# A recurrent layer between two expert layers: key rows in groups that begin with four steps, and three residual sums moved to TensorE and ScalarE

## The edit

The groups of keys and queries are now 4, 12, 16, 16 and 16 steps, so there are two more placements per tile. The accumulator of an expert pass no longer starts from a product with zeros: it starts from twice the input of the tile, so that ScalarE's copy of it, times one half, is the residual sum, for x1 and the output at once (256 columns). The cell's output is summed with x1 in PSUM by a third matmul, and ScalarE copies it. The three sums of VectorE are gone. The routing and the inputs of the cell have new slots, and the gates of the first two expert pairs of a pass are spread by TensorE later than their up products.

```diff
-GRP = 16
-NGRP = STEPS // GRP
+STARTS = (0, 4, 16, 32, 48, STEPS)
+NGRP = len(STARTS) - 1
...
+def gates_later(p, e):
+    return 1 < p <= TILES and e < 2
+def later_gates_at(e):
+    return 85 + 4 * e
...
-def output_at(p):
+def sums_after(p):
     if p == TILES:
-        return TILES, 45
+        return TILES, 22
     if p == TILES + 1:
-        return TILES, 2 * STEPS - 1
-    return p, OUT_AT if p < TILES + 2 else 2 * STEPS - 1
+        return TILES, STEPS - 1
+    return p, SUMS_AFTER
...
-STATS, AGGR, EPS = (22, 33), (25, 34), 37
-XN, BIASED, MAX, REPLACE, CHOSEN, PICKED = (41, 42), 50, (53, 54), (57, 58), 61, 62
-TOTAL, SCALED, INVERSE, WEIGHTS = 65, 66, 69, (70, 73)
+STATS, AGGR, EPS = (18, 30), (22, 33), 34
+XN, BIASED, MAX, REPLACE, CHOSEN, PICKED = (38, 42), 50, (54, 57), (58, 62), 65, 66
+TOTAL, SCALED, INVERSE, WEIGHTS = 69, 70, 73, (74, 78)
-ROUTE_PE, ROUTE_ACT = (42, 44, 73), (44, 48, 76)
+ROUTE_PE, ROUTE_ACT = (42, 44, 78), (44, 48, 80)
...
-CELL_SILU, CELL_PRODUCT, CELL_MATMUL, CELL_SUM = (92, 24), (98, 26), 26, 30
-X1_AT, OUT_AT = 86, 87
-INPUTS_DVE = (88, 89, 90, 94, 102, 105, 106, 107)
+CELL_SILU, CELL_PRODUCT, CELL_MATMUL, CELL_SUM = (92, 24), (98, 26), 26, 28
+SUMS_AFTER = 42
+INPUTS_DVE = (87, 89, 90, 94, 102, 105, 106, 110)
-INPUTS_ACT = (95, 97, 101, 104, 112, 116, 117, 120)
-PLACE_V = {GRP * r + GRP - 6 + 2 * b: (r + 1, b) for r in range(NGRP - 1) for b in range(B)}
+INPUTS_ACT = (95, 97, 101, 104, 108, 112, 116, 120)
+PLACE_V = {2: ((1, 0), (1, 1))} | {STARTS[r] - 6 + 2 * b: ((r, b),) for r in range(2, NGRP) for b in range(B)}
...
# TensorE
+    ins = pe.matmul(to[:, cols], WU[:, e, :, :], XT[p % 2][:, both, :], start=True, stop=True)
+    if not gates_later(p, e):
+        ins = spread_gates(p, e)
+    ins.then_inc(up_done, 1)
...
+def later_gates(p, e):
+    pe.wait_ge(ga, (p + 1) * GA)
+    pe.wait_ge(silu_done, p * EC + e + 1)
+    spread_gates(p, e).then_inc(later_gates_done, 1)
...
-    pe.matmul(acc_ps[:, 0:2 * D], IDENT[:], ZERO[:], start=True, stop=False)
+    if p > 0:
+        pe.wait_ge(sums_done, p)
+    else:
+        pe.wait_ge(twice_built, 1)
+    both, cols = us_of(p)[1:]
+    pe.matmul(acc_ps[:, cols], TWICE[:], XX[p % 2][:, both, :], start=True, stop=False)
...
+    pe.matmul(cell_ps[:, 256:384], CO[:, h, :, :], WO[:, h, :], start=(h == 0), stop=False)
+pe.matmul(cell_ps[:, 256:384], IDENT[:], X1OUT[j % 2][:, 0, :], start=False, stop=True).then_inc(y_done, 1)
...
# ScalarE
+def sums(p):
+    us, both, cols = us_of(p)
+    act.wait_ge(down_done, (p + 1) * EC)
+    if p >= 5:
+        act.wait_ge(out_stored[p % 2], 32 * ((p - 3) // 2))
+    act.mul(X1OUT[p % 2][:, both, :], acc_ps[:, cols], 0.5).then_inc(sums_done, 1)
+def cell_sum(j):
+    act.wait_ge(y_done, j + 1)
+    act.copy(XX[(j + 3) % 2][:, 1, :], cell_ps[:, 256:384]).then_inc(x2_done, 1)
...
-    if there(k - 1) and there(k) and t in (STEPS - 3, STEPS - 2):
-        place_v(k, 0, t - (STEPS - 3))
+    if there(k - 1) and there(k) and t == STEPS - 2:
+        for b in range(B):
+            place_v(k, 0, b)
...
# VectorE
-def first_sum(p):
-    dve.wait_ge(down_done, (p + 1) * EC)
-    dve.scalar_tensor_tensor(X1[p % 2][:], acc[0], 0.5, XA[p % 2][:], ALU.mult, ALU.add).then_inc(x1_done, 1)
-def output_sum(p):
-    j = p - 3
-    dve.wait_ge(down_done, (p + 1) * EC)
-    if j > 0:
-        dve.wait_ge(out_stored, 32 * j)
-    dve.scalar_tensor_tensor(OT[:], acc[1], 0.5, X2[j % 2][:], ALU.mult, ALU.add).then_inc(out_ready, 1)
-def cell_sum(j):
-    dve.wait_ge(y_done, j + 1)
-    dve.tensor_tensor(X2[j % 2][:], cell_ps[:, 256:384], X1[j % 2][:], ALU.add).then_inc(x2_done, 1)
```

More of the change, by code:

```diff
@@ L150, in macaron_program @@
         POW = sb("POW", [P, 16])
[L151 to L156, removed]
+        TWICE = sb("TWICE", [P, P])
+        XX = [sb(f"XX{i}", [P, 2, D]) for i in range(2)]
+        X1OUT = [sb(f"X1OUT{i}", [P, 2, D]) for i in range(2)]
         XT = [sb(f"XT{i}", [P, 2, P]) for i in range(2)]
@@ L213, in macaron_program @@
         x_in = [sem("x_in0"), sem("x_in1")]
+        later_gates_done = sem("later_gates_done")
         stats_done = [sem("stats_done0"), sem("stats_done1")]
@@ L217, in macaron_program @@
         up_done, silu_done, gated, down_done = sem("up_done"), sem("silu_done"), sem("gated"), sem("down_done")
-        x1_done, out_ready, out_stored = sem("x1_done"), sem("out_ready"), sem("out_stored")
+        sums_done, twice_built = sem("sums_done"), sem("twice_built")
+        out_stored = [sem("out_stored0"), sem("out_stored1")]
         pd, pp, pt, pa = sem("pd"), sem("pp"), sem("pt"), sem("pa")
@@ L261, in _ @@
                 for b in range(B):
-                    sp.dma_start(XA[i][b * STEPS:(b + 1) * STEPS, :], x[b, i * STEPS:(i + 1) * STEPS, :]).then_inc(x_in[i], 16)
+                    sp.dma_start(XX[i][b * STEPS:(b + 1) * STEPS, 0, :], x[b, i * STEPS:(i + 1) * STEPS, :]).then_inc(x_in[i], 16)
             w_up_rows = w_up.rearrange("(c m) d f -> d c m f", m=2)
@@ L274, in iteration @@
                 if there(k + 2) and there(k):
-                    sp.wait_ge(x1_done, k + 1)
+                    sp.wait_ge(sums_done, k + 1)
                     sp.sem_inc(carried, 1)
                     for b in range(B):
-                        sp.dma_start(XA[k % 2][b * STEPS:(b + 1) * STEPS, :],
+                        sp.dma_start(XX[k % 2][b * STEPS:(b + 1) * STEPS, 0, :],
                                      x[b, bass.ds((k + 2) * STEPS, STEPS), :]).then_inc(x_in[k % 2], 16)
                 if there(k - 3):
-                    sp.wait_ge(out_ready, k - 2)
+                    sp.wait_ge(sums_done, k + 1)
                     sp.sem_inc(carried, 1)
@@ L284, in iteration @@
                         sp.dma_start(out[b, bass.ds((k - 3) * STEPS, STEPS), :],
-                                     OT[b * STEPS:(b + 1) * STEPS, :]).then_inc(out_stored, 16)
+                                     X1OUT[k % 2][b * STEPS:(b + 1) * STEPS, 1, :]).then_inc(out_stored[k % 2], 16)
                 if there(k):
@@ L297, in iteration @@
                         if there(k - 1):
-                            sp.wait_ge(pq_done, (k - 1) * STEPS + GRP * (r + 1))
+                            sp.wait_ge(pq_done, (k - 1) * STEPS + STARTS[r + 1])
                         for rows_dram, dst, arrived, stored in ((key_rows, KB, kb_in[r], k_stored),
@@ L304, in iteration @@
                             for s in range(4):
-                                steps = slice(GRP * r, GRP * r + GRP)
+                                steps = slice(STARTS[r], STARTS[r + 1])
                                 sp.dma_start(dst[N * s:N * s + N, steps, :, :].rearrange("p t g w -> p (t g w)"),
@@ L314, in _ @@
             each_iteration(iteration)
-            sp.wait_ge(out_stored, 32 * TILES)
+            for i in range(2):
+                sp.wait_ge(out_stored[i], 16 * TILES)
         @block.gpsimd
@@ L373, in up @@
                 if e == 0:
-                    pe.wait_ge(ga, (p + 1) * GA)
+                    pe.wait_ge(ga, p * GA + 1 if gates_later(p, e) else (p + 1) * GA)
                     if p == LAST_TILE_PASS:
@@ L384, in up, with spread_gates @@
                 to = up_ps[e % deep(p)]
-                pe.matmul(to[:, cols], WU[:, e, :, :], XT[p % 2][:, both, :], start=True, stop=True)
-                pe.matmul(to[:, 256 + cols.start:256 + cols.stop], SEL[:, 2 * e:2 * e + 2, :],
-                          CT[p % 2][:, both, :], start=True, stop=True).then_inc(up_done, 1)
+                ins = pe.matmul(to[:, cols], WU[:, e, :, :], XT[p % 2][:, both, :], start=True, stop=True)
+                if not gates_later(p, e):
+                    ins = spread_gates(p, e)
+                ins.then_inc(up_done, 1)
+            def spread_gates(p, e):
+                us, both, cols = us_of(p)
+                return pe.matmul(up_ps[e % deep(p)][:, 256 + cols.start:256 + cols.stop], SEL[:, 2 * e:2 * e + 2, :],
+                                 CT[p % 2][:, both, :], start=True, stop=True)
+            def later_gates(p, e):
+                pe.wait_ge(ga, (p + 1) * GA)
+                pe.wait_ge(silu_done, p * EC + e + 1)
+                spread_gates(p, e).then_inc(later_gates_done, 1)
             def shared_up(p):
@@ L442, in cell_output @@
                 for h in range(2):
-                    ins = pe.matmul(cell_ps[:, 256:384], CO[:, h, :, :], WO[:, h, :],
-                                    start=(h == 0), stop=(h == 1))
-                ins.then_inc(y_done, 1)
+                    pe.matmul(cell_ps[:, 256:384], CO[:, h, :, :], WO[:, h, :], start=(h == 0), stop=False)
+                pe.matmul(cell_ps[:, 256:384], IDENT[:], X1OUT[j % 2][:, 0, :], start=False, stop=True).then_inc(y_done, 1)
             def background(k, slot):
@@ L459, in background @@
                                 up(p, e)
+                        for e in range(2):
+                            if gates_later(p, e) and k == p - 1 and slot == later_gates_at(e):
```

(46 more changed lines are left out.)

## The program it belongs to

```python
def layer(x):                                   # x: 2 x 1024 x 128, f32
    x = x + 0.5 * ffn(layernorm(x))             # 64 experts of width 64, top 8, plus a shared one
    x = x + cell(layernorm(x))                  # the recurrence below
    x = x + 0.5 * ffn(layernorm(x))             # same weights as the first ffn
    return x

def step(S, k, v, q, beta):                     # per head: S 32x32; 8 heads, 1024 steps
    kn = k / (norm(k) + 1e-6)
    delta = v - S @ kn
    S = tanh(beta[..., None] * S + delta[..., None] * kn[..., None, :])
    Sq = S @ q
    return S, Sq * silu(Sq)                     # the outputs of all steps times W_out
```

## Baseline

| | before |
|---|---|
| time, median of 3 (range) | 1649.57 us (1649.32 to 1651.54) |
| profiled execution: its own time, its span | 1647.74 us, 1646.0 us |
| VectorE busy | 1551.8 us (94%) |
| ScalarE busy | 1517.2 us (92%) |
| TensorE busy | 1168.8 us (71%) |
| chain that ended last | VectorE 67%, issue 13%, ScalarE 6%, TensorE 5% |
| both engines in 734 to 1118 us (384 us, four tiles) | VectorE 377.50 us, ScalarE 370.70 us |
| one ScalarE copy from PSUM, 128x256 and 128x128 (mean) | 0.354 us, 0.26 us |
| one placement of values by ScalarE (128x32, mean of 128) | 0.237 us |

### Profiler output for the unedited kernel

One profiled execution on the slowest core, in us unless ns is written; L12 is line 12 of the kernel. 1 busy time (PEld: TensorE's weight loads), 2 busy tenths in 40 slices (PEclk: granted clock), 3 DMA queues, 4 the chain that ended last, 5 costly groups with the idle time before them and its releaser, 6 DMA issues.

```text
span 1646.0 us, 39322 instructions
## 1 busy us (share of the span) xinstructions
PE 1168.8 (71%) x7100; PEld 1015.3 (62%) x7100; DVE 1551.8 (94%) x14494; ACT 1517.2 (92%) x7119; POOL 50.3 (3%) x59
## 2 busy tenths in 40 slices
PE   6476677776667777667777766777766777767686
PEld 6365566665556666556666655666655666666576
DVE  4599999999999999999999999999999999999993
ACT  3599999999999999999999999999999999999992
POOL 0000000000000000000000000000000000000000
PEclk9687699999999999999999999999999999996797
DMA  5734518081450907246090633709054270815400
GB/s 128 151 65 98 120 36 183 5 176 41 97 122 21 199 5 159 58 87 132 10 209 6 142 74 69 151 7 196 22 124 94 53 167 3 191 27 120 99 3 3
DMA packets 78827, 150.27 MB, mean 91 GB/s; under 512 B 53040, under 2 KB 62192, under 8 KB 62192
## 3 DMA queue, kind: packets, MB, share of 16 engines
q1 hardware_dynamic: 78576, 147.77, 42.2%
HBM read 142.41 MB, written 5.31 MB: 90 GB/s over the span
## 4 chain that ended last, share of the span: by engine, by line
DVE 67%; issue 13%; ACT 6%; PE 5%; DMA 4%; SPq 4%; POOL 0%; POOLq 0%; DVEq 0%; ACTq 0%
DVE PR L808 16%; DVE UU L820 14%; DVE WT L814 13%; DVE HG L756 8%; DVE PQ L828 7%; DVE DEL L808 5%; DMA QB<-query_rows 3%; SPq L295 2%; ACT QS L566 2%; ACT SR L573 2%; ACT qs_ps L566 1%; SPq L306 1%; PE acc_ps L401 1%; PE up L385 1%; PE up L386 1%
## 5 line engine op out<-in xcount | busy, mean ns | idle before, releaser
L385 PE MATMUL up<-XT,WU 128*128 128x256 f32 (+1 forms) x1152 | 366.9, 402 | 407.4 <-DVE HG L756 401.9
L808 DVE CUSTOM_DVE_ANT_0 PR<-SR,KB 128x33 f32<-128x33 f32 x4096 | 612.7, 186 | 17.8 <-ACT KB L556 7.3
L566 ACT ACTIVATE qs_ps<-SR,BN 128x32 f32<-128x32 f32 x2048 | 575.6, 281 | 9.8
L573 ACT ACTIVATE SR<-UU 128x64 f32<-128x64 f32 x2048 | 515.3, 252 | 39.2 <-DVE UU L820 20.9
L566 ACT ACTIVATE QS<-SR,BN 128x32 f32<-128x32 f32 x2048 | 532.4, 308 | 0.0
L385 PEld LDWEIGHTS up<-XT,WU 128*128 128x128 f32 x1152 | 183.1, 200 | 482.7 <-DVE HG L756 475.6
L814 DVE TENSOR_TENSOR WT<-KB,DEL 128x64 f32<-128x64 f32 x2048 | 439.4, 215 | 8.5 <-issue 0.2
L828 DVE TENSOR_TENSOR PQ<-SR,QB 128x128 f32<-128x128 f32 x1024 | 381.1, 372 | 4.6 <-DMA QB<-query_rows 4.2
L401 PE MATMUL acc_ps<-WD,HG 128*128 128x128 f32 x2048 | 341.8, 283 | 10.0 <-DVE HG L756 8.7
L401 PEld LDWEIGHTS acc_ps<-WD,HG 128*128 128x128 f32 x2048 | 319.0, 198 | 38.4 <-DVE HG L756 16.5
L808 DVE DVE_READ_ACCUMULATOR2_ANT DEL<- 128x1 f32 x4096 | 328.7, 80 | 0.6 <-issue 0.2
(11 more groups left out here) (95 smaller groups left out, 528.6 us busy)
## 6 DMA issues: line engine op xcount, KB each, us to landing
KB<-key_rows SPq DMA_DIRECT2D x256, 264.0 KB, 14.3
QB<-query_rows SPq DMA_DIRECT2D x256, 256.0 KB, 17.5
key_rows<-KT SPq DMA_DIRECT2D x64, 33.0 KB, 2.5
WU<-in_w_up SPq DMA_DIRECT2D x4, 512.0 KB, 6.8
WD<-in_w_down SPq DMA_DIRECT2D x4, 512.0 KB, 7.5
query_rows<-QT SPq DMA_DIRECT2D x64, 32.0 KB, 2.0
XA<-in_x SPq DMA_DIRECT2D x32, 32.0 KB, 2.1
out_y<-OT SPq DMA_DIRECT2D x32, 32.0 KB, 1.9
```

Source lines behind the costliest of these rows:

```text
L385: pe.matmul(to[:, cols], WU[:, e, :, :], XT[p % 2][:, both, :], start=True, stop=True)
L566: ins = act.activation(QS[h][:, hh, :], SR[:, (t - 1) % RING, g, 0:N], ACT.Identity, scale=beta[:, hh, h, t:t + 1])
L573: act.activation(SR[:, t % RING, g_of(h), 0:N], UU[:, g_of(h), :], ACT.Tanh).then_inc(s_done, 1)
L808: ins = dve.tensor_tensor_reduce(PR[:, g, :], SR[:, (t - 1) % RING, g, :], KB[:, t, g, :], 1.0, 0.0, ALU.mult, ALU.add, DEL[:, g:g + 1])
```

## Timing with the edit

The kernel now needs 0.86% less time.

The changed kernel takes 1635.30 us (median of 4, 1634.09 to 1638.21) against 1650.32 us (1649.32 to 1651.54) for the kernel before on the same chip: a ratio of 0.9914, 95% interval 0.9898 to 0.9931, so 15.0 us less. Its profiled execution took 1634.09 us, with a span of 1632.3 us.

A forecast was written before the change was run, and what follows sets the result against it. VectorE and ScalarE, both nearly full, hand the recurrence to each other twice per step; 6 + 5 + 4 - 1.5, about 13.5 us of 1649.6, gave 1636 us, range 1624 to 1648 us.

The forecast's parts named there:

- the small first group: Before the first step, VectorE waits 7.3 us behind the first key load; a quarter of those bytes was to gain 4 us.
- the two tanh copies apart: Two-step stretch where ScalarE ran two tanh copies in one step, 0.59 us longer; half in 16 tiles, about 5 us gain.
- the moved sums: Three sums of 4.5 us each leave VectorE; 6 us gain taken of 13.5 us, 4.5 us net of ScalarE's charge.
- ScalarE's extra work: Copies and two more placements in each tile's even steps, 17 us in all; only 1.5 us loss charged.
- The other side: ScalarE has no room: 17 us land on the loop, sums worth nothing, about 1658 us; slower by over 0.2%: chance 0.12.

## Looking back

### Why the prediction was right, and which terms were not

The kernel went from 1650.3 to 1635.3 us; 1636 us was forecast, by a sum of 13.5 us. The total held, but by luck in part: two of its terms, 4 us for the small first group and 5 us for the two tanh copies apart, were about right; the 4.5 us that the moved sums were to bring net of ScalarE's new work did not come; and the routing's new slots, worth 4.0 us when undone alone, stood in no term and made up for it.

**Main cause: where the background stands in a step, not how much of it there is.** With the new slots of the routing and of the cell's inputs put back, and the small group and the moved sums kept, the kernel took 1645.7 us: 10.4 of the 15.0 us are the slots. The forecast had a part of that, as the two tanh copies apart. The small first group alone, in the kernel before, is worth 4.0 us (1649.9 to 1645.9 us). The two make 14.4 us, which leaves next to nothing for the moved sums and the gates that TensorE now spreads later.

**The sums taken from VectorE, forecast at 6 us: wrong for the change as it stands.** With the three sums back on VectorE in the changed kernel it took 1636.9 us, 1.6 us more with intervals that overlap; and the small group with the moved sums but the old slots was no faster than the small group alone (ratios 0.9978 and 0.9977 to the kernel before). The step that failed was to take part of an operation's length as gain and to charge ScalarE's copies almost nothing. In the changed kernel VectorE waits 7.3 us for ScalarE's sum in front of the statistics of x1, 1.8 us of it ahead of the first step. With the statistics one slot later that wait is gone but for its first occurrence and the kernel takes 1632.3 us; still steps 43 and 44 are then as long as before, because the copy now stands in front of the next tanh, for which VectorE waits. So the sums of x1 and of the output gained nothing by moving. The cell's sum did, together with the new slots, which put the statistics that read it into its place: with the statistics of x1 one slot later the kernel is 4.7 us faster than with all three sums on VectorE (1632.25 against 1636.92 us), and 4.5 us stand in the step that held the cell's sum. The change as made lost some 3 us of this to the wait.

**ScalarE's extra work, forecast at a loss of 1.5 us because even steps have room: too little.** The two more placements per tile delay the tanh of the following odd step; that step is longer by 3.9 us over 16 tiles with the small group alone, and by 4.1 us in the changed kernel. The room was read off VectorE's long even step, but a copy at the end of ScalarE's even step is in front of the odd step's tanh.

**The two tanh copies apart, forecast at 5 us: right in place, a little large.** With the slots of the cell's inputs put back the kernel took 1639.3 us, 4.0 us more. Over the tiles 3.8 us of the difference stand in step 59, behind the tanh copies, and 1.9 us (5.0 less 3.1) are the scaled keys' move from step 53 to step 55, which the prediction had not counted; other steps gave part of it back.

**The first group of four, forecast at 4 us at the start: right in size, 4.0 us alone, by another sum.** The first step starts 2.9 us earlier, and 7.4 us of waits for query and key loads at the turns of tiles go, about half of them in the first two tiles; the placements take 3.9 us of it back, and 2.7 us go in small pieces.

**The routing's slots: missing.** With them alone put back the kernel took 1639.3 us, 4.0 us more. In an odd step the outer product starts 0.23 us after the second multiplication of the delta whether or not a short operation stands between them; centring a tile's input costs 0.14 us there and 0.25 us behind a subtraction. The new slots put 14 of the routing's operations into such gaps in a tile, where the old ones put 9. Five more gaps of about 0.11 us in 16 tiles would be some 9 us, an estimate, twice what was measured: that the slots pay is shown, how the gaps add up to the 4.0 us is not.

**The other side** (1658 us if ScalarE had no room at all) did not come about, but half of its mechanism did: ScalarE's new work was not free, and took back what the sums gave.

The Trainium skill, "VectorE: DVE Perf Modes", section "Rules for kernel authors", advises for chained operations to minimize their number and not their semaphores. Here 49 VectorE instructions fewer (14494 to 14445), with ScalarE's copies in their place, were worth 1.6 us and not clear of the noise, while the same operations of both engines in other slots were worth 10.4 us; no run here takes operations away without putting others in.

**Left open.** The two sets of slots put back together cost 10.4 us, each alone 4.0 us; why the sum is exceeded by 2.4 us was not settled, and it is hardly beyond the noise (the medians come from more than one chip, with intervals of 1.5 to 2.7 us to either side). The gates that TensorE spreads later were not undone alone. Each ledger rests on one profiled execution.

### What to carry to other kernels

Where two engines pass a recurrence to and fro, look for the gaps that a dependency leaves in every step, and put background work there before cutting it: here an operation that held up the next by no more than the gap was free (the reciprocal, 0.11 us), and a longer one cost that time less the gap (the centring, 0.14 us in place of 0.25 us). Work moved to the other engine is not hidden because that engine's step looks shorter; ask what it stands in front of there, and let its reader come a slot later. Trace both kernels step by step, from one fixed instruction to the next: the ledger names the step that pays, and single undo runs then price it.

### What was not expected of the hardware

The gap behind the delta: a multiplication with a sum, whose result is read out by a second instruction, is followed 0.11 us later by an operation that does not wait for it (852.60 to 852.71 us), but 0.23 us later by one that does (857.99 to 858.22 us). And an operation costs less than the length that the profile shows for it: the gate product is 0.41 us long, yet the next operation starts 0.33 us after it. The Trainium skill, "Vector Engine (DVE) Microarchitecture Reference", section "Measured stream behaviour on trn2", gives about 75 ns per instruction and 1.04 ns per column; for its 256 columns this is an estimate of 0.34 us, and the trace agrees with 0.33 us (851.19 to 851.52 us in the changed kernel).
